# A quarter of the last butterfly stage on GpSimd, and a new order of work on every engine, in a two-layer quantised feed-forward kernel

### What is the reference?

```
def act_quant(x):    q = clip(round(x * 127 / max|x|), -128, 127) / scale      # per row; 128 in layer 1
def weight_quant(w): clip(round(w / mean|w|), -1, 1) * mean|w|                  # ternary
# layer 0
h = einsum(x, cond0[subject]) + bias
h = silu(act_quant(rms_norm(h)) @ weight_quant(w1).T + b1)          # 512 -> 2048
h = layer_norm(gelu(h), ln_g, ln_b)
x = x + act_quant(rms_norm(h)) @ weight_quant(w2).T + b2            # 2048 -> 512
# layer 1
g = einsum(x, cond1[condition])
i = silu(act_quant(g) @ weight_quant(w_gate).T) * (act_quant(g) @ weight_quant(w_up).T)
x = x + act_quant(fwht(i)) @ weight_quant(w_down).T                 # fwht: Walsh-Hadamard over 2048
```

### What was edited?

One piece of arithmetic moves: the first quarter (512 of 2048 values per row) of the fourth butterfly stage goes from VectorE to GpSimd. VectorE does the other 1536 values, takes their largest magnitude into a column that lies next to the quarter, and then takes the largest magnitude of that column and the quarter together (513 values). The first butterfly of the next tile waits for the quarter.

```diff
+        most_and_quarter = arena[:, 5 * INNER - 1:5 * INNER + D]
...
+            def butterfly4_quarter(u, tile):
+
+                pool.wait_ge(fly_done, done(u, tile, 10, 8))
+                v, w = (x[:, 0:D].rearrange("p (a b n) -> p a b n", b=2, n=P) for x in (fly0, fly1))
+                nc.gpsimd.tensor_tensor(w[:, :, 0, :], v[:, :, 0, :], v[:, :, 1, :], ALU.add).then_inc(fly_quarter, 1)
+                nc.gpsimd.tensor_tensor(w[:, :, 1, :], v[:, :, 0, :], v[:, :, 1, :], ALU.subtract).then_inc(fly_quarter, 1)
...
                 dve.wait_ge(had_done, done(u, tile, 4, n + 3))
+                if n == 0 and has(u, tile - 1):
+                    dve.wait_ge(fly_quarter, done(u, tile - 1, 2))
                 nc.vector.tensor_tensor(fly0[:, cols], low_half[:, n, :], high[:, :], ALU.add).then_inc(fly_done, 1)
+                if n == 1 and has(u, tile - 1):
+                    dve.wait_ge(yamax_ready, done(u, tile - 1, 1))
...
             def butterfly4(u, tile):
-                butterfly(u, tile, 3, fly1, fly0)
+
+                dve.wait_ge(fly_done, done(u, tile, 10, 8))
+                (a, b), (s, d) = pair(fly0[:, D:], 0), pair(fly1[:, D:], 0)
+                nc.vector.tensor_tensor(s, a, b, ALU.add).then_inc(fly_done, 1)
+                nc.vector.tensor_tensor(d, a, b, ALU.subtract).then_inc(fly_done, 1)
+
+            def amax_most_of_y(u, tile):
+
+                dve.wait_ge(fly_done, done(u, tile, 10))
+                nc.vector.tensor_reduce(fly0[:, INNER - 1:INNER], fly1[:, D:], AX.X, ALU.max, apply_absolute_value=True)\
+                    .then_inc(ymost_ready, 1)
 
             def amax_y(u, tile):
-                dve.wait_ge(fly_done, done(u, tile, 10))
-                nc.vector.tensor_reduce(c("yamax", tile % 2), fly1, AX.X, ALU.max, apply_absolute_value=True)\
+                dve.wait_ge(ymost_ready, done(u, tile, 1))
+                dve.wait_ge(fly_quarter, done(u, tile, 2))
+                nc.vector.tensor_reduce(c("yamax", tile % 2), most_and_quarter, AX.X, ALU.max, apply_absolute_value=True)\
                     .then_inc(yamax_ready, 1)
```

```diff
-        MAGNITUDES = {"act": ((W1, 1), (W1, 0), (W1, 3), (W1, 2), (W2, 0), (W2, 2), (W2, 1), (W2, 3), (GATE, 0), (GATE, 2), (GATE, 3), (UP, 1), (UP, 2), (UP, 3), (DOWN, 1), (DOWN, 0), (DOWN, 2), ),
-                      "dve": ((GATE, 1), (UP, 0), (DOWN, 3), ),}
-        ROUNDINGS = {"act": ((W1, 1), (W1, 3), (W2, 2), (W2, 0), (W2, 3), (GATE, 0), (GATE, 2), (GATE, 1), (GATE, 3), (UP, 0), (UP, 3), (DOWN, 3), (DOWN, 2), ),
-                     "dve": ((W1, 0), (W1, 2), (W2, 1), (UP, 1), (UP, 2), (DOWN, 0), (DOWN, 1), ),}
+        MAGNITUDES = {"act": ((W1, 1), (W1, 0), (W1, 3), (W2, 0), (W2, 1), (W2, 3), (GATE, 0), (GATE, 2), (GATE, 1), (GATE, 3), (UP, 0), (UP, 1), (UP, 2), (UP, 3), (DOWN, 0), (DOWN, 2), (DOWN, 1), (DOWN, 3), ),
+                      "dve": ((W1, 2), (W2, 2), ),}
+        ROUNDINGS = {"act": ((W1, 1), (W2, 3), (GATE, 0), (UP, 3), ),
+                     "dve": ((W1, 0), (W1, 2), (W1, 3), (W2, 2), (W2, 0), (W2, 1), (GATE, 2), (GATE, 1), (GATE, 3), (UP, 0), (UP, 1), (UP, 2), (DOWN, 0), (DOWN, 1), (DOWN, 3), (DOWN, 2), ),}
```

```diff
             def step(u, i):
+                if has(u, i - 7):
+                    chain_x1(u, i - 7, 0)
+                    chain_x1(u, i - 7, 1)
+                    chain_x1(u, i - 7, 2)
+                    chain_x1(u, i - 7, 3)
                 if has(u, i - 4):
                     chain_x0(u, i - 4, 5)
...
                 if has(u, i - 5):
                     mean_h(u, i - 5)
+                if has(u, i - 8):
+                    butterfly4_quarter(u, i - 8)
+                if has(u, i - 6):
+                    residual_bias(u, i - 6)
                 if has(u, i - 8):
                     chain_out(u, i - 8, 0)
```

More of the change, by code:

```diff
@@ L495, in step @@
                     load_row("b1")
+                if first(u, i - 4):
+                    load_raw(DOWN, 1)
+                    load_row("g")
+                if first(u, i - 3):
+                    load_raw(DOWN, 0)
+                if first(u, i - 4):
+                    load_raw(DOWN, 2)
+                if first(u, i - 2):
+                    load_raw(UP, 0)
+                if first(u, i - 4):
+                    load_row("lnb")
+                    load_raw(DOWN, 3)
+                if first(u, i - 2):
+                    load_raw(UP, 1)
+                if first(u, i):
+                    load_raw(W1, 2)
+                if first(u, i - 2):
+                    load_raw(UP, 2)
+                if first(u, i):
+                    load_raw(W1, 3)
                 if has(u, i - 5):
@@ L1037, in step @@
                     magnitude(W1, 1)
[L1038 to L1040 removed]
                 if has(u, i - 5):
                     silu_h(u, i - 5)
+                if first(u, i):
+                    magnitude(W1, 0)
+                if has(u, i - 4):
+                    take_x0(u, i - 4)
+                if first(u, i):
+                    magnitude(W1, 3)
                 if has(u, i - 7):
                     round_x1(u, i - 7)
+                if first(u, i - 3):
+                    round_weight(GATE, 0)
                 if has(u, i - 5):
                     gelu_h(u, i - 5)
[L1047 to L1048 removed]
                 if has(u, i - 7):
@@ L1051, in step @@
                 if first(u, i - 1):
-                    round_weight(W1, 3)
-                if first(u, i - 4):
-                    round_weight(UP, 0)
-                if first(u, i - 2):
-                    magnitude(GATE, 3)
+                    magnitude(W2, 3)
+                if has(u, i - 7):
+                    silu_gate(u, i - 7, 1)
+                    silu_gate(u, i - 7, 2)
                 if has(u, i - 5):
@@ L1086, in step @@
                     take_inter(u, i - 7, 0)
+                if first(u, i - 5):
+                    magnitude(DOWN, 1)
                 if has(u, i - 8):
                     take_y(u, i - 8, 0)
+                if first(u, i - 2):
+                    magnitude(GATE, 1)
+                if first(u, i):
+                    magnitude(W2, 0)
+                if has(u, i - 7):
+                    take_inter(u, i - 7, 1)
+                if has(u, i - 8):
+                    take_y(u, i - 8, 1)
@@ new lines, in step @@
+                if has(u, i - 3):
+                    square_x0(u, i - 3)
+                if has(u, i - 5):
+                    square_v(u, i - 5)
+                if has(u, i - 7):
+                    silu_gate(u, i - 7, 3)
+                if first(u, i - 2):
+                    magnitude(GATE, 3)
+                if first(u, i - 4):
+                    round_weight(UP, 3)
+                if has(u, i - 7):
+                    keep_low(u, i - 7, 0)
+                    take_inter(u, i - 7, 2)
+                    take_inter(u, i - 7, 3)
@@ L1089, in step @@
+                if first(u, i):
+                    round_weight(W1, 1)
+                if first(u, i - 4):
+                    magnitude(DOWN, 0)
+                if first(u, i - 1):
+                    magnitude(GATE, 0)
+                    magnitude(GATE, 2)
+                if first(u, i - 5):
+                    magnitude(DOWN, 3)
+                if has(u, i - 5):
+                    round_h(u, i - 5)
+                if has(u, i - 7):
+                    keep_low(u, i - 7, 1)
                 if first(u, i - 3):
@@ L1105, in step @@
-                if has(u, i - 5):
-                    square_v(u, i - 5)
-                if first(u, i - 1):
+                    magnitude(UP, 2)
+                if has(u, i - 6):
+                    keep_x1(u, i - 6)
+                if has(u, i - 5):
+                    take_h(u, i - 5, 0)
+                if first(u, i - 2):
+                    round_weight(W2, 3)
+                if first(u, i):
                     magnitude(W2, 1)
-                if first(u, i - 3):
-                    round_weight(GATE, 3)
@@ L1533, in step @@
                 if first(u, i):
+                    magnitude(W1, 2)
                     mean_of(W1)
                     round_weight(W1, 0)
-                if first(u, i - 7):
-                    place(DOWN, 2, 0)
+                    clip(W1, 0)
+                if first(u, i - 1):
+                    mean_of(W2)
+                    clip(W1, 3)
+                if first(u, i):
+                    clip(W1, 1)
+                if first(u, i - 1):
+                    round_weight(W2, 2)
+                if has(u, i - 7):
+                    amax_x1(u, i - 7)
+                if first(u, i - 2):
+                    mean_of(GATE)
+                if has(u, i - 8):
+                    butterfly1(u, i - 8, 1)
+                if first(u, i - 4):
+                    place(GATE, 0, 1)
                 if first(u, i - 6):
-                    round_weight(DOWN, 0)
+                    place(UP, 3, 0)
                 if first(u, i - 1):
-                    place(W1, 1, 0)
```

(290 more changed lines are left out.)

860 lines of the change are left out of this document (313 added, 547 removed), and 30 rows, old and new, of the table LAST_USERS.

### What did one profiled run look like?

How to read it: one execution, slowest core, us unless ns; L and a number is a source line. 1 busy time by engine, 2 the same in 40 slices (tenths; PEclk the granted TensorE clock), 3 DMA queues, 4 the chain that set the end, 5 groups by cost and what they waited for, 6 DMA issues and landing times. The chain is left out here.

```text
span 1024.9 us, 19523 instructions
## 1 busy us (share of the span) xinstructions
PE 928.1 (91%) x5840; PEld 553.9 (54%) x5939; DVE 922.2 (90%) x968; ACT 925.3 (90%) x1071; POOL 433.2 (42%) x814
## 2 busy tenths in 40 slices
PE   1557699999999999999999999999999999999897
PEld 0434455555555555555555555555555555555564
DVE  2988789999999999999999999999999999999975
ACT  6989879999999999999999999999999999999752
POOL 0023444444445545544544455455444453453310
PEclk9867899999999999999999999999999999999999
DMA  9790000100111101101001111111000010000000
GB/s 361 269 395 27 24 11 23 34 22 26 35 34 34 33 33 33 33 22 32 22 23 33 33 33 33 33 33 33 23 32 30 16 45 23 22 23 24 11 11 21
DMA packets 32495, 52.33 MB, mean 51 GB/s; under 512 B 12228, under 2 KB 12484, under 8 KB 31044
## 3 DMA queue, kind: packets, MB, share of 16 engines
q1 hardware_dynamic: 32452, 51.79, 14.9%
HBM read 43.39 MB, written 8.39 MB: 51 GB/s over the span
## 5 line engine op out<-in xcount | busy, mean ns | idle before, releaser
L1949 PE MATMUL pB<-gate_up_t,xq_t 128*128 128x512 bf16 x993 | 235.2, 379 | 2.3 <-ACT arena L1005 0.5
L1949 PEld LDWEIGHTS pB<-gate_up_t,xq_t 128*128 128x128 bf16 x1024 | 98.7, 98 | 114.2 <-ACT arena L1005 0.9
L1949 PE MATMUL pB<-w_t,xq_t 128*128 128x512 bf16 x505 | 132.5, 385 | 17.6 <-ACT arena L996 10.9
L1937 PE MATMUL pB<-ident,arena 128*128 128x128 f16 (+1 forms) x1520 | 131.9, 238 | 5.0 <-DVE arena L1521 1.5
L2002 PE MATMUL pB<-had,arena 128*128 128x128 f32 x1024 | 133.4, 278 | 1.2 <-ACT arena L1005 0.7
L1937 PEld LDWEIGHTS pB<-ident,arena 128*128 128x128 f16 (+1 forms) x1520 | 120.0, 113 | 25.3 <-DVE arena L1472 2.6
L2002 PEld LDWEIGHTS pB<-had,arena 128*128 128x128 f32 x1024 | 125.1, 192 | 14.7 <-ACT arena L996 5.0
L2020 PE MATMUL pB<-down_t,arena 128*128 128x512 bf16 x480 | 124.7, 383 | 3.0 <-DVE arena L1528 0.8
L2020 PE MATMUL pB<-w_t,hq_t 128*128 128x512 bf16 x483 | 120.5, 381 | 4.3 <-ACT hq_t L974 1.4
L1394 DVE TENSOR_TENSOR arena<-arena 128x1024 f32<-128x1024 f32 x96 | 117.4, 1223 | 3.6 <-PE pB L1937 0.8
L1395 DVE TENSOR_TENSOR arena<-arena 128x1024 f32<-128x1024 f32 x96 | 116.8, 1217 | 0.0
(11 more groups left out here) (133 smaller groups left out, 1864.2 us busy)
## 6 DMA issues: line engine op xcount, KB each, us to landing
x<-in_x_dram SPq DMA_DIRECT2D x32, 256.0 KB, 2.6
xb<-in_x_dram SPq DMA_DIRECT2D x32, 256.0 KB, 2.7
out_dram<-arena SPq DMA_DIRECT2D x32, 256.0 KB, 2.0
gate_up_t<-in_L_ffn_w_dram SPq DMA_DIRECT2D x4, 1024.0 KB, 8.8
arena<-in_L_ffn_w_dram SPq DMA_DIRECT2D x4, 1024.0 KB, 13.3
arena<-in_L_ffn_w_gate_dram SPq DMA_DIRECT2D x4, 1024.0 KB, 19.6
arena<-in_L_ffn_w_up_dram SPq DMA_DIRECT2D x4, 1024.0 KB, 7.5
arena<-in_L_ffn_w_down_dram SPq DMA_DIRECT2D x4, 1024.0 KB, 9.1
```

What stands on the lines that cost most here:

```text
L1937: last = nc.tensor.transpose(dst[:, b * P:(b + 1) * P], src[:, (first + b) * P:(first + b + 1) * P], eye[:, :])
L1949: last = nc.tensor.matmul(dst[:, :], x_t[:, k, :], w_t[:, k, n * D:(n + 1) * D], start=(k == 0), stop=(k == KD - 1))
```

### How long did it take before?

| | before |
|---|---|
| time, median of 3 | 1028.33 us |
| profiled execution's own time | 1026.7 us |
| its span | 1024.9 us |
| TensorE matmul busy | 928.1 us (91%) |
| ScalarE busy | 925.3 us (90%) |
| VectorE busy | 922.2 us (90%) |
| GpSimd busy | 433.2 us (42%) |
| TensorE weight load busy | 553.9 us (54%) |
| mean granted TensorE clock | 0.975 |

### Did it help?

New time over old: 1.0148, so slower.

| | before | after |
|---|---|---|
| time, median | 1027.88 us (4 runs) | 1042.43 us (4 runs, 1041.91 to 1043.07) |
| profiled execution, its span | 1024.9 us | 1040.8 us |
| TensorE matmul busy | 928.1 us | 937.4 us |
| VectorE busy | 922.2 us | 927.6 us |
| ScalarE busy | 925.3 us | 910.0 us |

The ratio after to before is 1.0148, 95% interval [1.0133, 1.0163]: the kernel became 14.6 us slower. The forecast was 1019 us with a range of 1006 to 1031.

The account below looks back on a forecast made before the run. Three engines were taken as full at once, TensorE fullest, so only some of VectorE's gain reaches the end: 1028.3 - 6 (0.2 us per tile, 32 tiles) - 3 (entry) is about 1019 us, range 1006 to 1031.

Parts of the forecast that it names:

- The sum: Whole kernel: 1028.3 us less about 6 us over the 32 tiles and 3 us from the entry, about 1019 us.
- a better order and VectorE's slack win 0.2 us per tile: Loop over the 32 tiles: added slack and new order gain 0.2 us per tile, about 6 us.
- TensorE's idle share: Steady part, 500 to 600 us: 2.2 us idle in 100, all a better order can win, at most 20 us.
- The wait of 18.8 us in 550: TensorE's wait for ScalarE's gate activations, claimed as a good part of its idle time.
- the quarter relieves VectorE by 0.45 us per tile: Fourth butterfly stage: about 0.6 us leaves VectorE, split maximum adds about 0.15; gain 0.45 us per tile, 14 in all.
- the split maximum: VectorE, each tile: cutting the maximum of 2.275 us in two adds about 0.15 us of fixed cost.
- moving nine roundings to VectorE wins 3 us in the entry: Entry: nine roundings leave ScalarE at 1.99 us, reach VectorE at 1.28 us; gain 3 us.
- The strongest way to end slower: Each tile: GpSimd delivers quarter and residual's bias late by 0.4 us, about 1041 us; chance of slower 0.18.

### Why was the prediction wrong?

The main cause of the measured loss is the new order of the unrolled end, in its last two and a half tiles, together with the PSUM banks that go with it. With those instructions and their banks put back to the old order, and everything else new, the kernel took 1029.76 us: 2.1 us over the kernel before instead of 14.6. With the order alone put back, in the new banks, it took 1034.67 us, 7.1 us over. Which of the engines' lists matters most was not separated. The last tile is what ends the kernel, and once the others are done nothing runs beside it. In the traces the new end does tile 29's w_down products on TensorE first, and tile 31's condition product behind all four of their parts (at 987.0 us; before at 979.0, ahead of them). VectorE then takes tile 31's input only behind two whole butterfly stages of tile 30 (at 995.4 us; before at 984.5, ahead of them). So TensorE waits 2.74 and 3.59 us, starts tile 31's gate products at 995.9 us instead of 985.2, and ends the Hadamard products at 1016.4 us instead of 1000.7. The old order kept tile 29's w_down products and tile 30's residual back, as work to lie between the steps of tile 31.

- **The sum left out the end.** It had a gain of 0.2 us for each of the 32 tiles (6 us) and one for the entry (3 us), and so took the order behind the loop for no worse than it was. This is the step that failed: the end is worth +13.4 us from tile 21 to tile 31 (the last residual is 2.5 us later at tile 21 and 15.9 at tile 31), against forecast gains of 9 us elsewhere. The lists of the end could have told it: in the old one the w_down products of tile 29 alternate with the gate products of tile 31, in the new one they all stand ahead of them.
- **That a better order and VectorE's slack win 0.2 us per tile.** Missed. TensorE's idle share, 2.2 us in 100, was taken for what could be won, but no gain came: a tile took 28.26 us instead of 28.10. The wait of 18.8 us in 550 that was given as a good part of the idle time is that of the weight loads and is more than all the idle time of the matmuls there; the matmuls' own wait for the gate's activations was less than half of it, 8.7 us in the kernel before from 300 to 850 us (`PE pB L1949 <- ACT arena L996: 8.7, 20, 0.5`). That wait is not in the list of the kernel after, and TensorE's idle time in 100 us still went from 2.2 to 2.4 us. Two runs show that VectorE's load is not in the pitch: with the quarter given back to VectorE the time was 1042.35 us and the pitch 28.24 us, and with the quarter alone moved in the old order the time was 1027.32 us against 1027.57 (ratio 1.0000, interval 0.9990 to 1.0009) and the pitch 28.13. What makes the new loop 0.16 us per tile slower was not isolated; the idle time ahead of TensorE's matmuls, summed over its groups for 20 tiles, is 13.6 us before and 12.6 us after, so the idle time doesn't account for it and the cause stays open.
- **That the quarter relieves VectorE by 0.45 us per tile.** Right in kind, too large: two three-quarter instructions take 0.975 and 1.001 us where two whole ones take 2.44, which saves 0.46 and not 0.6, and the split maximum costs 0.16 more (0.15 was expected), so 0.30 us remain, 10 us in all. GpSimd pays 1.54 us, against 1.3 in the forecast. It gained nothing in time: with the quarter alone moved the ratio was 1.0000.
- **That moving nine roundings to VectorE wins 3 us in the entry.** Missed: the last residual of tile 0 starts at 172.69 us after and 172.38 before; five more traces with the new entry have 173.2 to 174.5, and one more with the old has 172.75, so the new entry is rather about 1 us longer. ScalarE was relieved (910.0 us busy instead of 925.3), but the entry didn't get shorter by it; what it waited for was not tested.
- **The strongest way to end slower, 1041 us by a GpSimd that delivers late in every tile.** The time came close by luck, as the mechanism was wrong: with the quarter back on VectorE the kernel took 1042.35 us, so nothing was won, and the waits of the kernel after from 300 to 850 us list none of VectorE or ScalarE for GpSimd.
- **The clock, for which the sum had no term.** In the gap the granted clock fell to 0.57 between 990 and 1000 us, so part of that stretch ran at 1.2 instead of 2.4 GHz, and 31 products took 9.92 us. With filler matmuls in the gap the kernel took 1040.06 us, so about 2 us of the 14.6 are the clock's there. The Trainium skill, in TensorE: Matmul & The Clock Gate (HAM oscillation), tells of the like, a TensorE that falls back to half its clock when it idles between bursts; this trace agrees, in the two gaps of 2.74 and 3.59 us and the granted clock of 0.57. Those fillers left a second fall in place: ahead of the last tile's transposes TensorE is idle for 5.88 us (1.50 before), and 16 transposes and 15 products with w_down take 1.89 and 5.13 us, against 1.07 and 4.84 before and 1.07 and 3.40 with the old order and banks of the last tiles. So the clock is about 1.1 us more of the difference to the kernel before. This too goes back to the order: the old one does tile 30's w_down products behind tile 31's Hadamard products, and TensorE has work until shortly ahead of those transposes.

What is left, 2.1 us (the interval gives 1.0 to 3.1), agrees with the 2.5 us that the new entry and loop had cost by tile 21. In the trace of the run with the old order and banks of the last tiles, 3.9 of the 4.1 us by which its span is longer than that of the kernel before are there at tile 21.

### What carries over to other kernels?

Where a software pipeline drains, price the drain on its own: find the last tile's chain (its first product, each hand-over, its last product), and look in the diff for whether work of older tiles stands ahead of it or between its steps. In this loop, with three engines 93% busy or more, the new order cost 0.16 us per tile, and in the end, where a wait can be filled only with what was kept back, it cost 13.4 us. An order and its buffer layout belong together: the old order in the new banks won back 7.5 us, and with its banks 12.5; and the old start of the end, put behind a loop that it wasn't made for, cost 8 us where the two meet.

### What did the runs show of the hardware?

In this kernel's traces an addition or subtraction of two SBUF operands on VectorE and one on GpSimd, when they meet, take longer than apart. In the loop the quarter starts when VectorE is at its maximum, and both keep their time: 0.95 us for each three-quarter instruction (the median) and 0.72 us for each GpSimd one. In the last tile GpSimd is free at once and the two meet, as some of them do in the two tiles ahead of it. VectorE's timeline of the kernel after, and GpSimd's:

```profile
1022.66 0.96 DVE L1507 TENSOR_TENSOR arena<-arena 128x768 f32<-128x768 f32 x1
1023.53 1.48 DVE L1508 TENSOR_TENSOR arena<-arena 128x768 f32<-128x768 f32 x1
1025.05 1.75 DVE L1513 TENSOR_REDUCE arena<-arena 128x1 f32<-128x1536 f32 x1
```

```profile
1022.71 1.49 POOL L572 TENSOR_TENSOR arena<-arena 128x256 f32<-128x256 f32 x1 [19.86 <-DVE arena L1397]
1024.16 1.44 POOL L573 TENSOR_TENSOR arena<-arena 128x256 f32<-128x256 f32 x1
```

GpSimd's instructions take twice as long (1.49 and 1.44 us), and VectorE's second takes 1.48 us instead of 0.95. With the quarter alone moved in the kernel before, the last tile shows the same (1.49 and 1.44 us, and 1.48). From the start of the fourth stage to the end of the maximum the last tile needs 1027.53 - 1022.66 = 4.87 us, where all on VectorE needed 1012.36 - 1007.67 = 4.69 us before. So where it stands on the path that ends the kernel the split is a loss of 0.2 us. The Trainium skill's page SBUF — State Buffer, section SBUF: two separate sides, in the notes on its diagram, says that the two engines hold a shared pair of ports in turn, for a whole instruction, when VectorE's has two SBUF inputs and GpSimd's reads SBUF. The rows agree, as they can be read as turns: GpSimd's first ends at 1024.20 us, 0.6 us behind the end of VectorE's first (1023.62); VectorE's second ends 0.8 us behind that (1025.01), and GpSimd's second 0.6 us later still (1025.60). Beside the maximum, which has one input, GpSimd's instructions in the loop keep their 0.72 us.
